# Router gates and sums of squares computed feature-major, token tables of one fp16 column, and other changes ahead of the first tile of a mixture-of-experts kernel

## What was changed

- One packed load takes the place of eight small ones (six ahead of the features, and the two of b1 and b2).
- The gates come from matmuls with the router weights stationary and 512 tokens moving, into 9 rows: eight experts and a ninth, the sum of squares. ScalarE squares the feature-major x, VectorE adds the two halves, and both split the sum. The 9 rows are copied and transposed back, 128 tokens at a time. Four buffers are in use for each step.
- The token-major x is no longer read in this stage; it is loaded behind it.
- The first weights' rest is computed by VectorE within the gate stage, no longer by GpSimd behind it; the ring's second side is filled by a DMA copy of the first side.
- The token tables hold one signed token number in fp16; one-hot matrices are fp16, in pairs of chunks. The first four entries have small tables of their own.
- The pacing tables are shorter and later; the rest of the row tables, and the results' rows, are made inside the first tile.

```diff
+        squares = [slots[3][:, n * HK * TG:(n + 1) * HK * TG].rearrange("p (k t) -> p k t", k=HK) for n in range(DEEP)]
+        square_sums = [slots[3][:, (DEEP * HK + n) * TG:(DEEP * HK + n + 1) * TG] for n in range(DEEP)]
+        gateT = [slots[2][0:EX, n * TG:(n + 1) * TG] for n in range(DEEP)]
+        HC = C // 2
+        HALF = (P + NU) * HC // 2
+        onehot_r, onehot_t = [], []
+        for n in range(4):
+            words = slots[2][:, n * HALF:(n + 1) * HALF].bitcast(F16)
+            onehot_r.append(words[:, 0:P * HC].rearrange("p (c r two) -> p c r two", r=P, two=2))
+            onehot_t.append(words[:, P * HC:].rearrange("p (c t two) -> p c t two", t=NU, two=2))
...
-            for dst, src in ((rms_sb[:, :], rms), (wg_sb[:, :, :], wg.rearrange("(k p) e -> p k e", p=P)),
-                             (condT_sb[:, :], condT), (gg_sb[:, :], gg), (wgb_sb[:, :], wgb.partition_broadcast(NB)),
-                             (ggb_sb[:, :], ggb.partition_broadcast(NB))):
-                sp.dma_start(dst, src).then_inc(small_in, 16)
+            sp.dma_start(packed_sb[:, :], packed).then_inc(packed_in, 16)
             for g in range(NX):
                 sp.dma_start(x_feat[:, :, g * TG:(g + 1) * TG],
                              xT[:, g * TG:(g + 1) * TG].rearrange("(k p) t -> p k t", p=P)).then_inc(feat_in[g], 16)
-                sp.dma_start(x_tok[:, g * GC * H:(g + 1) * GC * H].rearrange("p (c h) -> p c h", c=GC),
-                             x[g * TG:(g + 1) * TG, :].rearrange("(c p) h -> p c h", p=P)).then_inc(tok_in[g], 16)
...
+            sp.wait_ge(gateT_turned, NX)
+            sp.wait_ge(chunks_done, EC)
+            sp.dma_start(ring[:, SLOT:2 * SLOT].bitcast(F32), ring[:, 0:SLOT].bitcast(F32)).then_inc(side_copied, 16)
+            for g in range(NX):
+                sp.dma_start(x_tok[:, g * GC * H:(g + 1) * GC * H].rearrange("p (c h) -> p c h", c=GC),
+                             x[g * TG:(g + 1) * TG, :].rearrange("(c p) h -> p c h", p=P)).then_inc(tok_in, 16)
+            sp.wait_ge(side_copied, 16)
+            sp.sem_inc(chunks_rounded, EC)
+            sp.sem_inc(chunks_done, EC)
...
-            pool.wait_ge(chunks_rounded, EC)
-            for piece in range(EC):
-                at = piece * 2 * CH
-                nc.gpsimd.tensor_tensor(ring[:, at + CH:at + 2 * CH], raw_chunk(piece),
-                                        ring[:, at:at + CH].bitcast(F32), ALU.subtract).then_inc(chunks_done, 1)
...
+            def square_group(g):
+                act.wait_ge(feat_in[g], 16)
+                if g >= DEEP:
+                    act.wait_ge(squares_added, g - DEEP + 1)
+                nc.scalar.activation(squares[g % DEEP], x_feat[:, :, g * TG:(g + 1) * TG], ACT.Square
+                                     ).then_inc(squares_done, 1)
+            def round_sums(g):
+                act.wait_ge(squares_added, g + 1)
+                if g >= DEEP:
+                    act.wait_ge(gateT_done, g - DEEP + 1)
+                nc.scalar.activation(sums_split[g % DEEP][0][:, :], square_sums[g % DEEP], ACT.Copy
+                                     ).then_inc(sums_rounded, 1)
+            def copy_gates(g):
+                act.wait_ge(gateT_done, g + 1)
+                if g >= DEEP:
+                    act.wait_ge(gateT_turned, g - DEEP + 1)
+                nc.scalar.activation(gateT[g % DEEP], p_gateT[g % DEEP][0:EX, :], ACT.Copy).then_inc(gateT_copied, 1)
+            for g in range(NX + 2):
+                if g < NX:
+                    square_group(g)
+                if 1 <= g <= NX:
+                    round_sums(g - 1)
+                if g >= 2:
+                    copy_gates(g - 2)
+                if 5 <= g < 5 + EC:
+                    act.wait_ge(raw_ready, EC)
+                    round_chunk(g - 5, 0)
...
+            def add_squares(g):
+                dve.wait_ge(squares_done, g + 1)
+                if g >= DEEP:
+                    dve.wait_ge(sums_ready, g - DEEP + 1)
+                V.tensor_tensor(square_sums[g % DEEP], squares[g % DEEP][:, 0, :], squares[g % DEEP][:, 1, :], ALU.add
+                                ).then_inc(squares_added, 1)
+            def rest_of_sums(g):
+                dve.wait_ge(sums_rounded, g + 1)
+                if g >= DEEP:
+                    dve.wait_ge(gateT_done, g - DEEP + 1)
+                rounded, rest = sums_split[g % DEEP]
+                V.tensor_tensor(rest[:, :], square_sums[g % DEEP], rounded[:, :].bitcast(F32), ALU.subtract
+                                ).then_inc(sums_ready, 1)
+            for g in range(NX + 1):
+                if g < NX:
+                    add_squares(g)
+                if g >= 1:
+                    rest_of_sums(g - 1)
...
+            gates_of = p_gate[:, 0:C * EX].rearrange("p (c e) -> p c e", e=EX)
+            V.tensor_scalar(mean_sq[:, :].unsqueeze(2), gates_of[:, :, E:EX], 1.0 / H, 1e-6, ALU.mult, ALU.add
+                            ).then_inc(mean_ready, 1)
...
+            def first_tiles_of(n):
+                step(V.tensor_tensor(first_t[n], pairs(half(slot_t, n), 4), over_chunks(each_t[:, 0:4, :], 4), ALU.is_equal))
+                V.tensor_tensor(first_t[n], first_t[n], pairs(tokens(n), 4), ALU.mult).then_inc(first_ready, 1)
+            def tiles_of(n):
+                V.tensor_tensor(onehot_t[n], pairs(half(slot_t, n), NU), over_chunks(each_t, NU),
+                                ALU.is_equal).then_inc(in_tile_ready, 1)
                 dve.wait_ge(in_tile_ready, n + 1)
+                V.tensor_tensor(onehot_t[n], onehot_t[n], pairs(tokens(n), NU), ALU.mult).then_inc(tokens_ready, 1)
+            def rows_of(n):
+                V.tensor_tensor(onehot_r[n], pairs(half(slot_r, n), P), over_chunks(each_r, P),
+                                ALU.is_equal).then_inc(rows_ready, 1)
+            for n in range(2):
+                first_tiles_of(n)
+                rows_of(n)
+            tiles_of(0)
             def first_rows():
+                dve.wait_ge(first_done, 1)
+                step(V.tensor_copy(tab[:, 0:4], p_first[:, 0:4]))
+                step(V.scalar_tensor_tensor(tab_x[:, 0:4], tab[:, 0:4], 0.0, tab[:, 0:4], ALU.is_le, ALU.add))
+                V.tensor_scalar(take_row[:, 0:4], tab_x[:, 0:4], T / 2 - 1.0, None, ALU.add).then_inc(take_first, 1)
             first_rows()
...
+                if isinstance(tile, int) and n == 0:
+                    all_rows()
...
                     rest_of_hidden(tile, n, p_l2, h2T_rounded, h2T, h2T_ready)
+                if isinstance(tile, int) and n == 0:
+                    results_rows()
...
+            pace_of_tiles()
+            V.tensor_tensor(by_ce(prob[:, :]), by_ce(prob[:, :]), over_e(top[:, :]), ALU.subtract
+                            ).then_inc(logits_ready, 1)
+            V.tensor_tensor(by_ce(is_first[:, :]), e_of, over_e(which[:, 0, :]), ALU.is_equal)
+            step(V.tensor_tensor(by_ce(is_second[:, :]), e_of, over_e(which[:, 1, :]), ALU.is_equal))
+            tiles_of(1)
             features(0, 0)
-            tiles_times_column(3)
-            all_rows()
-            results_rows()
+            tiles_of(2)
+            tiles_of(3)
+            dve.wait_ge(extra_ready, 1)
             turns(dve, turn)
...
+            def gates_by_expert(g):
                 pe.wait_ge(feat_in[g], 16)
+                if g >= DEEP:
+                    pe.wait_ge(gateT_copied, g - DEEP + 1)
+                for k in range(HK):
+                    PE.matmul(p_gateT[g % DEEP][0:EX, :], wgf[:, k, 0:EX], x_feat[:, k, g * TG:(g + 1) * TG],
+                              start=(k == 0), stop=False)
+            def sums_by_expert(g):
+                pe.wait_ge(sums_ready, g + 1)
+                rounded, rest = sums_split[g % DEEP]
+                PE.matmul(p_gateT[g % DEEP][0:EX, :], ninth[:, :], rounded[:, :], start=False, stop=False)
+                PE.matmul(p_gateT[g % DEEP][0:EX, :], ninth[:, :], rest[:, :], start=False, stop=True
+                          ).then_inc(gateT_done, 1)
+            def gates_by_token(g):
+                pe.wait_ge(gateT_copied, g + 1)
+                for c in range(GC):
+                    at = (g * GC + c) * EX
+                    last = PE.transpose(p_gate[:, at:at + EX], gateT[g % DEEP][:, c * P:(c + 1) * P], ident[0:EX, 0:EX])
+                last.then_inc(gateT_turned, 1)
+            for g in range(NX + 3):
+                if g < NX:
+                    gates_by_expert(g)
+                if 1 <= g <= NX:
+                    sums_by_expert(g - 1)
+                if g >= 3:
+                    gates_by_token(g - 3)
+                if g == 3:
...
             PE.matmul(p_rank[:, 0:CW], earlier[:, :], chosen16[:, :], start=True, stop=True)
...
-            pe.wait_ge(slots_ready, 1)
-            keep_busy(9)
+            keep_busy(30)
+            def first_tables(n):
+                pe.wait_ge(first_ready, n + 1)
```

(110 more changed lines are left out.)

329 lines of the change are left out of this document (135 added, 194 removed).

## The computation

```python
var = mean(x * x, -1)                      # 4096 tokens of 256 features
gate = (rms_w * x * rsqrt(var + 1e-6)) @ wg_W + wg_b + (cond @ gg_W + gg_b)
gate_w = softmax(gate)                     # over 8 experts
cw = the two largest gate_w, 0 elsewhere   # top 2 of 8
h1 = relu(x @ W1[e] + b1[e])               # 256 -> 512
h2 = relu(h1 @ W2[e] + b2[e])              # 512 -> 512
y = sum over e of cw[e] * (h2 @ W3[e] + b3[e])      # 512 -> 256
i_scale = max(abs(y)) / 127
out = x + round(y / i_scale) @ ternary(weight).T * w_scale * i_scale + bias
```

## Where the time went without the edit

| | |
|---|---|
| median of 3 runs (lowest to highest) | 569.84 us (568.91 to 570.05) |
| the profiled execution's own time | 573.81 us |
| its span | 571.8 us |
| PE busy (matmul) | 494.0 us, 86% of the span |
| DVE busy | 326.1 us, 57% |
| ACT busy | 312.9 us, 55% |
| POOL busy | 217.0 us, 38% |
| PE on the chain that ended last | 82% of the span |

### One profiled run, no edit

One profiled execution on the slowest core, in us unless ns is written; L12 is line 12 of the kernel. 1 busy time (PEld: TensorE's weight loads), 2 busy tenths in 40 slices (PEclk: granted clock), 3 DMA queues, 4 the chain that ended last, 5 costly groups with the idle time before them and its releaser, 6 DMA issues.

```text
span 571.8 us, 13183 instructions
## 1 busy us (share of the span) xinstructions
PE 494.0 (86%) x3929; PEld 485.3 (85%) x3930; DVE 326.1 (57%) x467; ACT 312.9 (55%) x639; POOL 217.0 (38%) x353
## 2 busy tenths in 40 slices
PE   5960747999999999999999999999999999983354
PEld 5950647999999999999999999999999999983343
DVE  1149974746744484476347733675385673334977
ACT  2560834447833775485457644873675763447323
POOL 3014053243444543454434544445444453431300
PEclk9999987999999999999999999999999999996659
DMA  7950003511241114114111421123111136542217
GB/s 238 369 234 1 0 19 128 222 55 40 58 165 51 46 46 183 37 55 183 55 37 37 165 73 55 37 92 138 46 46 46 37 119 224 164 120 92 73 34 261
DMA packets 28609, 58.35 MB, mean 102 GB/s; under 512 B 4016, under 2 KB 20784, under 8 KB 27440
## 3 DMA queue, kind: packets, MB, share of 16 engines
q1 hardware_dynamic: 20832, 37.78, 18.8%
q0 software_dynamic: 6912, 18.88, 10.5%
q10 hardware_dynamic: 848, 1.47, 0.7%
HBM read 44.76 MB, written 13.37 MB: 102 GB/s over the span
## 4 chain that ended last, share of the span: by engine, by line
PE 82%; DVE 13%; issue 2%; ACT 1%; DMA 1%; SPq 1%; DVEq 0%; ACTq 0%
PE bank L1043 18%; PE bank L1044 18%; PE bank L1047 18%; PE bank L1071 6%; PE bank L1073 6%; PE bank L1072 6%; PE bank L989 5%; PE bank L1055 3%; DVE stage L934 2%; DVE amax L939 2%; DVE room L962 2%; PE bank L1016 1%; DMA slot<-in_xT 1%; PE bank L1129 1%; PE bank L975 1%
## 5 line engine op out<-in xcount | busy, mean ns | idle before, releaser
L588 ACT ACTIVATE bank<-bank,b_col 128x256 f32<-128x256 f32 x280 | 113.3, 443 | 150.3 <-PE bank L1047 128.1
L1043 PE MATMUL bank<-h1T_rounded,ring 128*128 128x256 f32 x560 | 140.8, 284 | 3.6 <-DVE h1T_rest L871 3.6
L1044 PE MATMUL bank<-h1T_rounded,ring 128*128 128x256 f32 x560 | 140.5, 283 | 0.0
L1043 PEld LDWEIGHTS bank<-h1T_rounded,ring 128*128 128x128 f32 x560 | 106.8, 191 | 3.9 <-issue 3.8
L1044 PEld LDWEIGHTS bank<-h1T_rounded,ring 128*128 128x128 f32 x560 | 106.7, 191 | 0.0
L871 DVE TENSOR_TENSOR h2T_rest<-bank,h2T_rounded 128x512 fp32r<-128x512 f32 x70 | 47.0, 687 | 101.9 <-ACT h2T_rounded L591 101.9
L482 POOL DMA_INDIRECT pair_rows<-y_both,put_now x70 | 76.9, 1099 | 56.7 <-DVE y_both L902 33.2
L1047 PE MATMUL bank<-h1T_rest,ring 128*128 128x256 f32 x560 | 90.0, 283 | 0.0
L1071 PE MATMUL bank<-ring,h2T_rounded 128*128 128x256 f32 (+1 forms) x280 | 83.0, 296 | 7.4 <-issue 7.4
L466 POOL DMA_INDIRECT rows<-in_x,take_now x72 | 71.2, 989 | 41.6 <-POOL take_now L462 29.4
L877 DVE TENSOR_TENSOR ring<-stage,ring x60 | 69.5, 1220 | 24.5 <-ACT ring L531 22.7
(11 more groups left out here) (185 smaller groups left out, 756.4 us busy)
## 6 DMA issues: line engine op xcount, KB each, us to landing
stage<-in_w SPq DMA_DIRECT2D x8, 2048.0 KB, 7.2
slot<-in_xT SPq DMA_DIRECT2D x8, 512.0 KB, 10.1
room<-in_x SPq DMA_DIRECT2D x8, 512.0 KB, 10.0
room<-pair_rows SPq DMA_DIRECT2D x4, 1024.0 KB, 5.5
stage<-pair_rows SPq DMA_DIRECT2D x4, 1024.0 KB, 5.3
out<-room SPq DMA_DIRECT2D x8, 512.0 KB, 2.9
rows<-in_x,take_now POOLq DMA_INDIRECT x72
pair_rows<-y_both,put_now POOLq DMA_INDIRECT x70, 2.5
```

The source lines that it names most:

```text
L588: last = nc.scalar.activation(part, part, ACT.Relu, bias=bias[:, bass.ds(e * MK + (2 * b + m), 1)])
L1043: PE.matmul(dst, rounded, part, start=(k == 0), stop=False)
L1044: PE.matmul(dst, rest, part, start=False, stop=False)
```

## Measured

Faster: a run takes 4.4% less time than it did.

| | before | after |
|---|---|---|
| median of 4 runs (lowest to highest) | 569.45 us (568.91 to 570.05) | 544.26 us (543.71 to 544.92) |
| ratio, 95% interval | | 0.9558 (0.9541 to 0.9574) |
| the profiled execution's own time | 573.81 us | 544.54 us |
| its span | 571.8 us | 542.6 us |
| PE / DVE / ACT / POOL busy | 494.0 / 326.1 / 312.9 / 217.0 us | 484.9 / 314.5 / 308.9 / 207.4 us |

The medians differ by 25.2 us, the two spans by 29.2 us. The two differ because the profiled execution of the kernel before was itself 4.4 us above its median.

The account below looks back on a forecast made before the run. The prediction took the tile loop to be bound by TensorE and unchanged, with gains only ahead of it: 2 + 8 + 1 + 8.5 + 5 = 24.5 us, plus 1.5 us for the clock, 26 us, so 543.8 us, range 536 to 551.

Parts of the forecast that it names:

- The loop carries the gain to the end.: Tile loop: bound by TensorE and unchanged, so what the first tile gains in start should be gained at the end.
- Gates, "net gain 2 us": Gate stage: gates end 4 us earlier, then the root and five small operations come behind them, 2 us more.
- the 36.4 us that the sum started from: Gate stage before the change: TensorE set its end, with 96 weight-bound matmuls in 20.49 us, to 36.4 us.
- Choice of experts, "8 us back": Choice of experts: four VectorE operations stretched beside GpSimd's split; moving the split into the gate stage gives back about 8 us.
- "1 us" for the slots: Stage from the choice of experts to the slots: shorter slot arithmetic gives 1 us.
- Slots to first rows, "5.5 us with fp16 at double rate, else 8": Token tables before the first rows: 14 us becomes 5.5 us with fp16 at double rate, else 8; gain 8.5 us.
- the fork: Slots to first rows: the stage takes 5.5 us if fp16 runs at double rate, else 8 us.
- First rows to second layer, "5 us, up to 4 more by the clock": This 23 us stage: gain 5 us; up to 4 more if TensorE, idle for less time, runs at its faster clock.
- the size set for the pacing tables: First rows to second layer: the pacing tables leave the path, 1.5 us.
- the 3.5 us set for the row conversions: First rows to second layer: row conversions that hold up h1's rest leave the path, 3.5 us.
- The clock, "1.5 us for a part": TensorE, first rows to second layer: 1.5 us added to the sum for a part of the faster clock.
- Ring copy and token loads may delay the gather by some us.: First gather: 4 MB of ring copy and 4 MB of tokens already queued may delay it by some us.

## Looking back

### Why the prediction came out right

The forecast was 543.8 us; measured were 544.26 us. The mechanism was right: the stages ahead of the tile loop became shorter, and the loop carried it on. The gates' term was mis-sized (3.5 us for 2), and some terms came out in sum though their parts did not.

- **The cause of the outcome.** The stages ahead of the first tile's second layer became 25.5 us shorter (96.5 to 70.9 us), the first result came 27.1 us earlier and the 35th 27.0 us; the medians differ by 25.2 us. The two largest parts are the token table's first rows, 14.2 to 5.4 us, and the choice of experts, 14.0 to 6.4 us.
- **The closeness of 0.5 us is in part luck.** The forecast gain was 26 us. At the first result, where the terms of the sum act, it was 27.1 us, and between the medians 25.2 us. The other 1.9 us are not explained: the one traced execution of the kernel before was slower than its median.
- **"The loop carries the gain to the end."** It does here (27.1 us at the first result, 27.0 us at the 35th). It isn't a law: with two buffers instead of four in the gate stage the loop gave back 1.8 of 4.2 us, and with the split back on GpSimd 0.8 of 4.8 us.
- **Gates, "net gain 2 us".** This is the term that was mis-sized: it measured 3.5 us. The end of the gates themselves moved as forecast, from the 36.4 us that the sum started from to 32.4 us, 4.0 us earlier. The root and its small operations cost 1.8 us, for 2. What the sum left out is the matmul pair that stood behind the gates in the kernel before (36.41 us, 1.16 us long) and held the scaled gates up to 37.67 us; after the change these two matmuls run behind the sixth of the eight groups of gates, at 22.88 us. ScalarE did wait for the first expert's weights (a load of 16.04 us on the chain), but only for 1.6 us. Four buffers carry this gain: with two, the stage ended 4.2 us later, so the scaled gates would have come 0.6 us later than in the kernel before.
- **Choice of experts, "8 us back", and "1 us" for the slots.** Measured 7.6 us and 0.9 us. The reason given, that GpSimd's split stretched VectorE's operations, was shown by an experiment: with the split back on GpSimd the kernel took 549.69 us, at 0.9667 of the kernel before instead of 0.9558. What the prediction didn't see is what sets the price: in that run three operations of 32 columns took 2.25 to 2.27 us each, as long as the 256-column ones had in the kernel before. The Trainium skill, page "SBUF — State Buffer", section "Who interferes with whom", says that VectorE operations with two SBUF inputs contend with a GpSimd operation that reads SBUF, under an exclusive lock, and that reductions don't. The traces agree: in the kernel before a 256-column reduction took 0.42 us amid the subtractions, a two-input operation of the same size 2.45 us. One of the three held operations had a single input; the same section says that such a `tensor_scalar` can run in a mode that takes both ports, and contends too.
- **Slots to first rows, "5.5 us with fp16 at double rate, else 8".** Measured 5.4 us. With the counts in f32 it took 8.3 us, so the fork was right on both sides: 2048 columns took 2.28 us instead of 1.22 us. The Trainium skill, page "VectorE: DVE Perf Modes", section "What auto-detection actually checks", asks for every tensor to be 16-bit with a step of 1; by that rule one f32 input suffices to lose the rate, and the trace agrees. The small tables for the first four entries make 2 us of this stage. About 4 us of it were not tried apart; that they come from one table column in place of two and from fewer ScalarE steps is argued, not shown.
- **First rows to second layer, "5 us, up to 4 more by the clock".** Measured 4.6 us, a sum that came out right while its parts moved against each other. The tile's features came 1.5 us sooner after the first rows, the size set for the pacing tables; but the token loads took back what more there was, as with these loads issued behind the first gather the features came another 1.8 us sooner after the first rows (7.1 for 8.9 us). From TensorE's last table matmul to the second layer the wait shrank by 3.2 us (4.1 to 0.9 us), for the 3.5 us set for the row conversions. With the conversions put back ahead of the tile this wait grew by 2.5 us, so they are most of it. The matmuls of the second token table, ahead of this wait, took 0.9 us less (1.68 for 2.60 us), which the sum did not have. The first layer lost 1.0 us (5.3 for 4.3 us): all its matmuls took 0.21 us (granted clock 0.50, the 1.2 GHz level), while in the kernel before they turned to 0.12 us after 3 us.
- **The clock, "1.5 us for a part".** The second layer ran at 0.12 us a matmul almost from its start (granted clock 1.00, the 2.4 GHz level, from 70.9 to 85 us), where before it had run at 0.21 us for its first 5.7 us (0.50), behind 4.1 us in which TensorE was busy for only 0.5 us. Between its start and the first result that gave 1.5 us. Against it stands the 1.0 us that the first layer lost, so the clock's net gain was about a third of the term.
- **"Ring copy and token loads may delay the gather by some us."** They do: the gather took 6.4 us from instruction to landing, and 2.9 us with the token loads issued behind it. At the first result that is worth 1.1 us, and nothing that the timing can show (543.52 us). The loads then delayed the next tile's gather instead, which landed 7.4 us after its instruction began, and TensorE waited for it.
- **Why parts undone one by one don't add up.** The split on GpSimd costs 4.8 us at the first result, two buffers 4.2, f32 counts 1.5, the conversions 1.5, the full tables 1.1: 13.1 us of 27.1. The packed load, the feature-major gates as such, the single table column, the pacing tables and the dummy matmuls that keep TensorE busy weren't tried alone. And a delay ahead is partly swallowed behind it: first rows that came 2.6 us later, with the small tables left out, gave a first result 1.1 us later, as the gather landed sooner and the first layer's last part ran at the higher clock. With f32 counts they came 2.7 us later and the first result 1.5 us; there the first tile's features waited for the second half of the first token table on TensorE and not for the gather.

### What to carry to other kernels

Where a serial stage of small VectorE operations sets the start of a long loop, look at what GpSimd does beside it: here a GpSimd subtraction held one VectorE operation (with two SBUF inputs, in one case a `tensor_scalar` with one) until it ended, however small that one was, so four subtractions of 9.2 us in all cost 6.2 us. Operations that read PSUM, reductions and a reciprocal were not held here, so what stands in the chain decides. Building one-hots only pays the 16-bit rate if every input is 16 bits wide, counts included. And before a difference of one or two us is believed, compare the same landmark in both traces (first result, last result, end): here a stage that nobody had touched moved the end by 2.5 us by the order of two operations. Such a landmark also mixes causes: the row conversions seem to cost 1.5 us at the first result and cost 2.5 us at the wait that they make, because the stage ahead of them ran at another clock in that trace. A transfer moved out of one wait can lengthen the next one of its kind, as the token loads did.

### What the runs showed of the hardware that was not expected

- A VectorE operation of 32 columns took 0.19 us alone and 2.27 us beside a GpSimd subtraction of 1024 columns; one that read its input from PSUM took 0.19 us beside it, and a reciprocal with one SBUF input 0.35 us, as without it.
- The same meeting decides the tail: eight VectorE operations took 3.26 us, or 7.50 us where GpSimd's 4.5 us addition began before the last of them. The tail is 46.6 to 47.0 us in the first case (five traces) and 49.1 to 49.4 us in the second (three).
- GpSimd's first gather instruction took 3.13 us in the kernel before, beside VectorE's 2.29 us comparison with two SBUF inputs, and 1.19 us after the change, where only short operations ran beside it. It ended 1.05 us after the comparison did. Whether the comparison is the cause was not tried.
